# Attention block and feed-forward block on eight cores: dense matmuls over the whole array, attention times V in two column groups

### What is the reference?

```python
q, k, v = (proj(x, w) for w in (Wq, Wk, Wv))          # 16 heads of 64
scores = einsum('bhqd,bhkd->bhqk', q, k) / sqrt(64) + causal_mask
out = einsum('bhqk,bhkd->bhqd', softmax(scores), v) @ Wo.T
x = layernorm(x + out)
xr = mu_r * x + (1 - mu_r) * x_prev                   # x_prev: x shifted by one token
xk = mu_k * x + (1 - mu_k) * x_prev
y = layernorm(x + sigmoid(xr @ Wr.T) * (square(relu(xk @ Wk.T)) @ Wv.T))
```

### What was edited?

The product helper of dense work issues one matmul over all 128 columns everywhere, not only in the first and last stretch. PV, and the denominators of the last pair of heads, are issued in two column groups of 64. The other denominators stay in groups of 32, and the scores stay as they are. The computed order of the work is the same.

```diff
-        ones = sb("ones", [128, 32], BF16)
+        ones = sb("ones", [128, 64], BF16)
...
-            def product(out, lhs, rhs, cch, wide):
-                w = 128 if wide else 32
-                for r in range(0, 128, w):
-                    mi = nc.tensor.matmul(out=out[r:r + w], lhsT=lhs[:, r:r + w], rhs=rhs,
-                                          start=(cch == 0), stop=(cch == NCH - 1))
-                return mi
+            def product(out, lhs, rhs, cch):
+                return nc.tensor.matmul(out=out, lhsT=lhs, rhs=rhs, start=(cch == 0), stop=(cch == NCH - 1))
...
-                    mi = product(out, lhs, rhs, cch, item in WIDE)
+                    mi = product(out, lhs, rhs, cch)
...
-                        for r in range(0, 128, 32):
+                        for r in range(0, 128, 64):
                             o = 512 * (r // 64)
-                            mi = nc.tensor.matmul(out=out[r:r + 32, q0:SPW], lhsT=ones[:], rhs=p[:, o:o + SPW - q0],
+                            mi = nc.tensor.matmul(out=out[r:r + 64, q0:SPW], lhsT=ones[:], rhs=p[:, o:o + SPW - q0],
                                                   start=begin, stop=d == 3)
...
-                    for r in range(0, 128, 32):
+                    for r in range(0, 128, 64):
                         o = 1024 * (k % NP) + 512 * (r // 64)
-                        mi = nc.tensor.matmul(out=PVb[r:r + 32, q0:SPW],
-                                              lhsT=Vt[:, D * j + 128 * t + r:D * j + 128 * t + r + 32],
+                        mi = nc.tensor.matmul(out=PVb[r:r + 64, q0:SPW],
+                                              lhsT=Vt[:, D * j + 128 * t + r:D * j + 128 * t + r + 64],
                                               rhs=P[:, o:o + n], start=j == 0, stop=j == 4 * c + 3)
```

### What did one profiled run look like?

The page is one execution under the profiler, slowest core; times in us unless marked ns, Lnnn a source line. Parts: engine busy times, 40 slices in busy tenths (PEclk is TensorE's granted clock), DMA queues, the critical chain, the costliest instruction groups (busy, mean ns, idle before and its releaser), DMA issues.

```text
span 1237.4 us, 46537 instructions; the slowest of 8 cores (1222.3 to 1237.4 us)
## 1 busy us (share of the span) xinstructions
PE 1174.2 (95%) x19034; PEld 582.9 (47%) x19044; DVE 763.4 (62%) x1083; ACT 715.3 (58%) x979; POOL 388.7 (31%) x480
## 2 busy tenths in 40 slices
PE   5998999899999999999999999999998999989996
PEld 2455544444444444446655555544444444434453
DVE  0012367567785767852558475655778477776887
ACT  1344657567677777854334544557667677667221
POOL 5001215521164111541216511452116401265152
PEclk9999999999999999999999999999999999989999
DMA  9978558965423258043585626452451426722303
GB/s 135 149 235 233 118 154 194 186 190 172 173 90 110 87 165 234 18 153 113 159 268 185 180 94 230 168 148 91 173 202 53 147 87 197 266 79 87 136 3 136
DMA packets 42688, 185.56 MB, mean 150 GB/s; under 512 B 6392, under 2 KB 7024, under 8 KB 27376
## 3 DMA queue, kind: packets, MB, share of 16 engines
q0 software_dynamic: 19584, 117.45, 33.3%
q1 hardware_dynamic: 22896, 65.13, 16.3%
HBM read 173.91 MB, written 31.72 MB: 166 GB/s over the span
## 4 chain that ended last, share of the span: by engine, by line
PE 85%; DMA 5%; issue 5%; POOL 2%; DVE 1%; ACT 1%; SPq 0%; POOLq 0%; DVEq 0%; ACTq 0%
PE DB L914 54%; PE S L985 11%; PE PVb L1037 11%; PE S L914 6%; PE DB L1020 2%; PE DB L969 2%; DMA ring<-wscr 2%; DMA ring<-wq 1%; ACT P L1117 1%; DMA x<-x 1%; DMA rb<-rscr 0%; POOL krelu L1356 0%; DMA rscr<-rec 0%; POOL rbuf L1349 0%; DMA y<-x 0%
## 5 line engine op out<-in xcount | busy, mean ns | idle before, releaser
L1117 ACT ACTIVATE P<-S 128x1024 bf16<-128x1024 f32 (+3 forms) x640 | 538.4, 898 | 142.4 <-PE S L985 140.9
L914 PE MATMUL DB<-xT,ring 128*32 128x512 bf16 (+1 forms) x3304 | 208.8, 380 | 18.9 <-DMA ring<-wq 13.9
L985 PE MATMUL S<-QO,Kt 64*128 64x512 bf16 (+3 forms) x1280 | 178.8, 352 | 11.3 <-ACT P L1117 8.5
L1037 PE MATMUL PVb<-P,Vt 128*32 128x512 bf16 (+3 forms) x2560 | 178.0, 355 | 2.8 <-DVE P L1162 2.4
L1371 POOL TENSOR_TENSOR QO<-u_s,rb 128x512 bf16<-128x512 f32 x63 | 88.9, 1412 | 279.8 <-DMA rb<-rscr 278.6
L1307 POOL DMA_DIRECT2D ring<-wscr x88 | 51.2, 582 | 335.9 <-PE DB L914 251.9
L914 PEld LDWEIGHTS DB<-xT,ring 128*32 128x32 bf16 (+1 forms) x3304 | 109.1, 97 | 90.4 <-issue 26.0
L1189 DVE TENSOR_TENSOR psum<-psum,P 128x2048 bf16<-128x2048 bf16 x96 | 121.1, 1262 | 37.4 <-ACT P L1117 36.3
L1162 DVE TENSOR_TENSOR P<-P,tri_s 128x512 bf16<-128x512 bf16 x128 | 71.6, 560 | 94.5 <-ACT P L1117 94.3
L914 PE MATMUL DB<-xk,ring 128*32 128x512 bf16 (+1 forms) x1824 | 112.3, 382 | 5.3 <-issue 2.8
L914 PE MATMUL DB<-ring,QO 128*32 128x512 bf16 (+1 forms) x1807 | 111.4, 379 | 4.6 <-issue 2.9
(11 more groups left out here) (145 smaller groups left out, 1401.0 us busy)
## 6 DMA issues: line engine op xcount, KB each, us to landing
ring<-wscr POOLq DMA_DIRECT2D x88, 1024.0 KB, 6.6
rb<-rscr SPq DMA_DIRECT2D x126, 128.0 KB, 4.0
x<-x SPq DMA_DIRECT2D x28, 512.0 KB, 6.2
y<-x SPq DMA_DIRECT2D x28, 512.0 KB, 5.6
wscr<-ring SPq DMA_DIRECT2D x12, 1024.0 KB, 8.2
xT<-xt POOLq DMA_DIRECT2D x6, 1024.0 KB, 11.4
ring<-wq POOLq DMA_DIRECT2D x8, 256.0 KB, 22.5
ring<-wk POOLq DMA_DIRECT2D x8, 256.0 KB, 23.0
```

What stands on the lines that cost most here:

```text
L914: mi = nc.tensor.matmul(out=out[r:r + w], lhsT=lhs[:, r:r + w], rhs=rhs, start=(cch == 0), stop=(cch == NCH - 1))
L985: mi = nc.tensor.matmul(out=S[k % 2][:, 512 * hh:512 * hh + n], lhsT=Kt[r, T * t + 128 * j:T * t + 128 * j + 128], rhs=QO[g % 2][r, SPW * ...
L1037: mi = nc.tensor.matmul(out=PVb[r:r + 32, q0:SPW], lhsT=Vt[:, D * j + 128 * t + r:D * j + 128 * t + r + 32], rhs=P[:, o:o + n], start=j == ...
L1117: nc.scalar.activation(out=P[:, p0:p0 + 1024].rearrange("p (h w) -> p h w", w=512)[:, :, 0:n], in_=S[k % 2][:].rearrange("p (h w) -> p h w ...
```

### How fast was the old version?

| | before |
|---|---|
| time, median of 3 | 1241.01 us (1239.41 to 1427.17) |
| profiled execution, its own time | 1238.81 us |
| its span (slowest core) | 1237.4 us, cores from 1222.3 |
| PE (matrix engine) busy | 1174.2 us, 95% |
| PE weight loads busy | 582.9 us, 47% |
| DVE / ACT / POOL busy | 62% / 58% / 31% |
| chain of waits: PE | 85% |
| PE matmuls, instructions | 19034 |
| dense matmul line | 54% of the chain |
| S line / PV line | 11% / 11% of the chain |
| S matmuls (four to a unit) | 1280 |
| PV matmuls (eight to a unit) | 2560 |
| masks (one to a diagonal unit) | 128 |
| granted clock, mean of each core | 0.987 to 0.993 |

### What happened to the run time?

New time over old: 1.013, so slower.

The changed kernel took 1260.57 us in the median (1255.67 to 1323.97, 5 runs) against 1241.01 us (5 runs). The ratio is 1.013, with a 95% interval of 1.0091 to 1.0168: slower, by about 16 us, clearly more than nothing and clearly less than the forecast 45. Some executions, of either kernel, ran with one half of the chip at a lower clock; the ratios leave them out, and the medians do not.

A forecast was written before the change was run, and what follows sets the result against it. The matrix engine was taken to set the time (busy 95% of the span). Plus 46 us for units before dense work, 13 for diagonals, minus 7 for transposes, minus 7 in waits: plus 45, 1286 us, range 1260 to 1306.

The forecast's parts named there:

- full-width dense products have nothing to gain in the array: Mid-kernel dense work: 32 matmuls in groups of 32 columns last 1.90 us, eight full-width ones 1.89, so no gain.
- PV to dense costs 0.11 us for a change of division: Passage from PV into dense work: 0.11 us more, part of 0.16 us on about 290 units, 46 us together.
- the diagonal units pay once more, 13 us: 128 diagonal units: a further change from 64 columns to the denominators' 32, about 0.1 us each, 13 us.
- full width to scores costs 0.05 us more than groups of 32: Passage from dense work to scores: 0.15 us from full width against 0.10 now, counted within the 46 us.
- transposes give 7 us back: 64 transposes lose a change of division against dense work, about 0.13 us each where they touch it: minus 7 us.
- waits for exponentials: Matrix engine's waits for exponentials: about 7 us of the added time should vanish in them.
- The other side: 64-column halves and full width might count as one division; only the transposes' saving is left, about 1236 us.

### Why was the prediction wrong?

It said 1286 us, 45 us slower, with a chance of 0.86 for slower by over 2%; 1260.57 was measured, with a ratio of 1.013, so about 16 us. That this lies inside the stated range of 1260 to 1306 is luck, by 0.6 us and with an offset that the sum did not have. The main cause: the changes of the array's division cost 37.5 us, not far from the forecast 45, but 19.7 us came back, most of them because the matrix engine no longer runs out of instructions. In what follows a division is how the array is split into row or column groups, a unit is one step of attention (one pair of heads, two blocks of keys), PV is its product of attention with V, and a passage is the place where one kind of matmul follows another. Point by point:

**That full-width dense products have nothing to gain in the array.** Right as a statement on the array: a product takes 0.216 us in four groups of 32 and 0.216 at full width. It was wrong as a statement on the time, and this is the main step that failed. The prediction put the number of instructions at nothing. The matrix engine's instructions come by DMA in blocks of 16 KB, 156 of them before and 73 after, and before the change the engine ran out of them: it stopped in the middle of dense runs, for instance for 2.76 us at 82 us on one core, and went on 1.30 us after a block had landed; 71 of the 72 gaps of this kind ended 1.07 to 1.67 us behind a landing. Summed over all gaps above 0.2 us that end 1.0 to 1.7 us behind a landing, these stalls fell from 15.9 to 2.5 us a core, of which some 3 and 1.5 us are chance. What the cores spend above the shortest of them, unit by unit, fell from 24.6 to 4.9 us. With the dense products alone at full width, and so 83 blocks, it fell to 5.0 us, and the 23.5 us that the changes of division added there were nearly all given back: that kernel took 1241.16 us beside 1239.35 us (its cores' mean span rose by 5.3 us, but they lie closer together and the slowest counts). With the full change and each dense product cut into four full-width matmuls, 145 blocks, the stalls came back in part (5.2 us a core; 23 gaps in like work, all 23 of them behind a landing) though nothing was in groups of 32 but the denominators.

The Trainium skill, Runtime: NRT & Kernel Launch, Instruction fetch mechanics, says that engines refill their instruction memory in 16 KiB blocks, with a DMA queue that the sequencer drives itself, and that the cost of crossing a block is mostly hidden. The trace agrees on the size of the blocks; that the cost is hidden holds here for the kernels with 73 to 97 blocks (the change as it is, with each dense product cut in two, or with PV left alone; 1.4 to 2.5 us, about chance), and not for the 156 of before, with 15.9 us.

**That PV to dense costs 0.11 us for a change of division.** Right. From PV's first matmul to the first dense one it was 0.442 us before and 0.555 after (0.014 of the difference is PV's own pace, below). The median extra of that passage was 0.000 us before and 0.099 us after, on 169 passages; from the denominators to dense work 0.104 us on 113. With only PV put into groups of 64 and the dense work left in groups of 32, PV to dense costs 0.096 us too, so it is the change itself and not the full width. The Trainium skill, TensorEngine Tiling (Array Packing), Key Properties, says that changing the tiling mode drains the engine; the traces agree, at about 0.10 us for each change between divisions here, in whichever direction.

**That the diagonal units pay once more, 13 us.** Right: 126 passages from PV to the denominators at 0.098 us are 12.3 us.

**That full width to scores costs 0.05 us more than groups of 32.** Wrong, and a misreading of the rows. It was taken from float32 transposes before scores, whose start-to-start pace is 0.109 us, by counting twelve of them as 1.31 us and putting the other 0.15 of the 1.46 us down to the passage. The single starts show that the second transpose of each group comes 0.165 us after the first: 0.055 of the 0.15 belongs to that start, and 0.096 to the passage, before the change as after it. Eight dense products reach the scores 1.833 us after their first start in groups of 32 and at full width alike, in the median. So on 284 passages this makes nothing in place of about plus 14 us.

**That transposes give 7 us back.** Over-sized. 31 passages between transposes and dense work lose their change of 0.10 us, 3 us in all.

**A term that was missing:** one pair of PV matmuls in 64 columns to the next comes 0.240 us apart, where four of 32 came 0.226 apart. On 320 pairs this makes 4 us.

Summed with their measured sizes, the terms of the array are 16.9 (PV to dense) + 11.7 (denominators to dense) + 12.3 (PV to denominators) + 4.4 (PV's pace) - 3.0 (transposes) = 42.3 us. The time from the first unit to the last, taken at each unit from the fastest of the eight cores, grew by 37.5. The 5 us between the two were not traced; they are also about the most that waits for exponentials can have absorbed, where 7 were forecast. So the array's bill was 37.5 us where 45 were predicted, in part because errors in both directions cancelled, and the forecast fell with the 19.7 us that came back from the irregular waits.

**The other side,** that 64 columns and the full width might count as one division, had 1236 us as its time. It is ruled out by the 0.099 us of that passage. A time near before was reached on another road, in the kernel that has the dense products at full width and leaves PV in four groups.

What is shown and what is not: that the engine waited for instructions in those gaps is shown by the landings, and that more instructions bring the gaps, with nothing dense in groups of 32, by the products cut in four. Of the 19.7 us, 13.4 (15.9 less 2.5) are gaps tied to a landing; 1 to 2 us of that are chance. The remaining 6.3 us vanish with them in the kernels with short lists, but were not traced one by one; at most 2.1 us of them are the lower clock, to which the granted clock falls behind long holes. The number of blocks is not all of it: before, 19% of the fetches begun with the DMA engines at least 90% busy had such a gap behind them, and 2% of those begun with them under half busy. No run changed the load of the DMA engines with the instructions left as they were, so its part is seen and not tested. Why 156 blocks bring nearly twice the stalls of 146 (the kernel with PV alone in groups of 64, 8.9 us) is open. No run had about 150 blocks at full width and 0.216 us a product: six empty instructions ahead of each dense matmul slow the engine themselves (1882.81 us), and 128-column matmuls take 0.224 us a product.

### What carries over to other kernels?

Count the instructions as well as the columns: splitting a product into four column groups cost nothing in the array here (0.216 us either way) but multiplied the list that must be fetched, and a hole inside a run with its data ready, given as "issue" and different on every core, is to be looked up against the instruction queue's landings. Merge matmuls where neighbours don't pay a change of division for it; here each change costs 0.10 us, and the dense products at full width between units in groups of 32 lost about as much by it as they gained. When the cost of a passage is read from a row, take the starts of single instructions, since what stands at the head of a group is easily booked at its end.

### What did the runs show of the hardware?

- Gaps tied to an instruction block's landing took 15.9 us a core of a kernel of 1240 us, some 3 of them by chance, with that queue at 0.9% of the DMA engines' time. Matmuls resumed 1.1 to 1.7 us after the block had landed, and the gaps stood where the DMA engines were full (behind 19% of the fetches there, and 2% of those with the DMA engines under half busy).
- Behind a hole of 2.76 us in the matrix engine's work the granted clock went from 2.4 to 1.2 GHz, and 30 dense matmuls took 2.63 us in place of 1.90.
- Every change between the divisions 64 rows, 128 by 32, 128 by 64 and 128 by 128 cost 0.09 to 0.11 us, in bf16 and between bf16 and float32; between full-width bf16 and full-width float32 transposes it was 0.003 us (31 passages).
- An empty instruction on the matrix engine is not free: 18528 of them made the kernel 622 us longer (1882.81 less 1260.57), 34 ns each on average.
- A full-width product in four matmuls of 128 columns took 0.224 us, in two of 256 columns 0.219 us and in one of 512 columns 0.216 us, so a load of 128 columns of weights for each 128 columns of data was nearly hidden.
- Two column groups of 64 were slower than four of 32: a pair of PV matmuls with 512 columns followed the one before it after 0.240 us, and four followed after 0.226.
